# Attention and a routed expert layer on eight cores: another order of the projections, centred down weights, a router in nine steps, and matmuls that nobody reads

**Profile.** The page is one execution under the profiler, slowest core; times in us unless marked ns, Lnnn a source line. Parts: engine busy times, 40 slices in busy tenths (PEclk is TensorE's granted clock), DMA queues, the critical chain, the costliest instruction groups (busy, mean ns, idle before and its releaser), DMA issues.

```text
span 181.2 us, 3535 instructions; the slowest of 8 cores (178.4 to 181.2 us)
## 1 busy us (share of the span) xinstructions
PE 150.4 (83%) x1320; PEld 100.0 (55%) x1320; DVE 116.0 (64%) x309; ACT 78.5 (43%) x150; POOL 46.2 (26%) x110
## 2 busy tenths in 40 slices
PE   0468998904299999988999999999998899999564
PEld 0367986802166756765665556555655566665512
DVE  4698366892057497488779999989993311313871
ACT  2315656643031321241117574757678665760110
POOL 4545424983020000000001322222232540240200
PEclk9999999995559999999999999999999999999755
DMA  6899345686581164275346318000000000000003
GB/s 151 228 304 277 106 127 150 168 176 198 119 227 45 37 159 93 56 208 162 56 58 109 115 49 309 0 5 1 4 4 1 4 2 4 0 4 0 0 2 116
DMA packets 15929, 17.36 MB, mean 96 GB/s; under 512 B 2656, under 2 KB 12384, under 8 KB 15656
## 3 DMA queue, kind: packets, MB, share of 16 engines
q1 hardware_dynamic: 15912, 17.14, 35.7%
HBM read 7.93 MB, written 0.52 MB: 47 GB/s over the span
## 4 chain that ended last, share of the span: by engine, by line
PE 54%; DVE 19%; ACT 9%; SPq 5%; DMA 4%; issue 4%; POOL 3%; ACTq 0%; DVEq 0%
PE banks L989 11%; PE banks L934 10%; PE banks L1038 10%; PE banks L1023 7%; PE banks L993 6%; DVE junk L730 5%; PE banks L1046 4%; DMA ks<-in_x 3%; DVE rest L776 3%; SPq L398 3%; DVE split L783 2%; ACT split L544 2%; ACT split L550 2%; DVE mx L733 2%; ACT pt L627 2%
## 5 line engine op out<-in xcount | busy, mean ns | idle before, releaser
L627 ACT ACTIVATE pt<-banks 128x512 f32<-128x512 f32 (+3 forms) x72 | 40.6, 599 | 19.4 <-PE banks L1023 18.7
L730 DVE CUSTOM_DVE_ANT_0 junk<-banks,strip 128x512 bf16<-128x512 f32 x64 | 42.7, 686 | 4.5 <-PE banks L934 4.4
L934 PE MATMUL banks<-ks,qs 96*128 96x512 bf16 x96 | 36.3, 394 | 7.6 <-DMA qs<-split 5.5
L503 POOL TENSOR_SCALAR_AFFINE_SELECT pt<-pt 32x128 f32<-32x128 f32 x64 | 19.5, 309 | 86.4 <-ACT pt L627 85.4
L1023 PE MATMUL banks<-qs,ks 106*128 106x128 bf16 (+7 forms) x288 | 27.1, 219 | 1.5 <-ACT pt L627 1.3
L1023 PEld LDWEIGHTS banks<-qs,ks 106*128 106x128 bf16 x288 | 20.3, 98 | 11.1 <-ACT pt L627 3.6
L1038 PE MATMUL banks<-pt,vg 128*32 128x128 f32 (+7 forms) x576 | 23.4, 279 | 0.5 <-POOL pt L503 0.4
L733 DVE TENSOR_REDUCE mx<-banks 128x1 f32<-128x512 f32 x32 | 22.0, 687 | 1.9 <-PE banks L934 1.9
L934 PEld LDWEIGHTS banks<-ks,qs 96*128 96x128 bf16 x96 | 9.2, 98 | 24.8 <-issue 14.9
L783 DVE TENSOR_TENSOR split<-rest,split 128x512 bf16<-128x512 f32 (+1 forms) x12 | 11.1, 921 | 12.6 <-ACT split L550 12.2
L989 PE MATMUL banks<-wv_hi,xT_hi 128*128 128x512 f32 x32 | 13.3, 524 | 4.7 <-POOL wv_lo L480 4.7
(11 more groups left out here) (96 smaller groups left out, 200.1 us busy)
## 6 DMA issues: line engine op xcount, KB each, us to landing
ks<-split SPq DMA_DIRECT2D x48, 128.0 KB, 2.4
ks<-in_x SPq DMA_DIRECT2D x8, 256.0 KB, 6.5
qs<-split SPq DMA_DIRECT2D x24, 64.0 KB, 2.0
ks<-in_wk SPq DMA_DIRECT2D x4, 256.0 KB, 6.6
ks<-in_wq SPq DMA_DIRECT2D x4, 256.0 KB, 6.0
ks<-in_wv SPq DMA_DIRECT2D x1, 1024.0 KB, 11.1
wo_sb<-in_wo SPq DMA_DIRECT2D x1, 1024.0 KB, 6.8
ks<-k_rows SPq DMA_DIRECT2D x4, 160.0 KB
```

The lines of the kernel that those rows point to most:

```text
L503: pool.affine_select(out=blk, in_=blk, compare_op=ALU.is_ge, fill=0.0, base=0, pattern=[[0, HG], [1, OWN]], channel_multiplier=-1).then_in ...
L627: act.activation(dst, src, ACT.Exp, scale=Q_SCALE).then_inc(s_exp, 1)
L730: dve.tensor_tensor_reduce(junk[:, AT[x] % RING, :], ring_bank(x), strip[:, :], 1.0, LOW, ALU.add, ALU.max, dst).then_inc(s_emptied, 1)
L934: pe.matmul(bank, qs[0:TERMS, t, j, i * P:(i + 1) * P], ks(t)[0:TERMS, j, c * CH:(c + 1) * CH], start=True, stop=True).then_inc(s_filled, 1)
```

**Old kernel.**

- time, median of 3 runs: 182.79 us (182.54 to 183.35)
- the profiled execution: 182.91 us; span of its slowest core 181.2 us
- granted TensorE clock, mean of that core: 0.932 of full speed
- PE busy: 150.4 us (83%)
- DVE busy: 116.0 us (64%)
- ACT busy: 78.5 us (43%)
- POOL busy: 46.2 us (26%)
- L730, a max unit with the strip: x64, 686 ns each
- L733, a max unit without it: x32, 687 ns each

**Computes.**

```
h = layernorm(x)                                # x: 2 x 1024 x 512
q, k, v = h @ Wq.T + bq, h @ Wk.T + bk, h @ Wv.T + bv    # 32 heads of 16
att = softmax(where(causal, q @ k.T / sqrt(16), -inf)) @ v
x = x + att @ Wo.T + bo
g = layernorm(x)
logits = g @ router_w.T + router_b              # 8 experts
gates = the two largest of softmax(logits), divided by their sum; 0 elsewhere
down = einsum('nd,erd->ner', g, A)              # 8 experts of rank 16
out = x + 0.5 * einsum('ner,eor->no', down * gates, Bm)
```

**Modification.** The projections take a new order: four of v follow the first seven of k and q, and the rest of q is spread between the others. The max units start two projections later (`ROOMS`), and the DMA queue gives the moves of the first heads precedence. Some normalisations and the transposes of x change places and engines, and all projections but one take the low part of x before the low part of w. The means are no longer subtracted from x2: the down weights are centred instead (`means_of_down`, `centre_down`, both in the last round), so that x2 is transposed uncentred, in two halves. The router has nine steps in place of fourteen. The down product and the router of tile 0 move into the last round of attention, and TensorE gets 20 matmuls of the identity ahead of the projections, and 18 and 4 near the end, that nobody reads.

```diff
@@ -58,9 +58,9 @@
-PROJ = [("k", 0, 0), ("k", 1, 0), ("k", 2, 0), ("k", 0, 1), ("q", 0, 0), ("k", 1, 1), ("q", 1, 0),
-        ("v", 0, 0), ("v", 1, 0), ("k", 2, 1), ("q", 2, 0), ("v", 2, 0), ("v", 3, 0),
-        ("k", 3, 0), ("k", 3, 1), ("q", 3, 0), ("v", 4, 0), ("v", 5, 0), ("v", 6, 0), ("v", 7, 0)]
+PROJ = [("k", 0, 0), ("k", 1, 0), ("k", 2, 0), ("k", 0, 1), ("q", 0, 0), ("k", 2, 1), ("k", 1, 1),
+        ("v", 0, 0), ("v", 1, 0), ("v", 2, 0), ("v", 3, 0), ("q", 1, 0), ("v", 4, 0), ("q", 2, 0),
+        ("k", 3, 0), ("v", 5, 0), ("v", 6, 0), ("q", 3, 0), ("v", 7, 0), ("k", 3, 1)]
 NPROJ = len(PROJ)
 CUTS = [u for u in range(NPROJ) if PROJ[u][0] != "v"]
...
@@ -69,21 +69,28 @@
 SB = 5
 TPC = CH // P
-TILES_BEFORE = {0: range(0, 3), 1: range(TPC, TPC + 2), 2: range(TPC + 2, TT)}
+TILES_AT = {(0, 0): (0, 1), (0, 4): (2,), (0, 8): (3,), (0, 16): (4,), (1, 2): (5,), (1, 11): (6,), (2, 9): (7,)}
 X_BANKS = (0, 1, 6, 7)
 XB = len(X_BANKS)
-ACT_NORMS = TPC
-PIECES = [("k", 0), ("k", 1), ("k", 2), ("q", 0), ("q", 1), ("k", 3), ("q", 2), ("q", 3)]
-PLACES = (0, 1, 2, 3, 0, 1, 3, 0)
+ACT_NORMS = (4, 5, 6, 7)
+DVE_NORMS = tuple(i for i in range(TT) if i not in ACT_NORMS)
+X_LOW_LAST = (2,)
+PIECES = [("k", 0), ("k", 1), ("k", 2), ("q", 0), ("q", 1), ("q", 2), ("k", 3), ("q", 3)]
+PLACES = (0, 1, 2, 3, 0, 3, 2, 1)
 STAGE = 4
-CUT_AFTER = {2: [("wv", 0)], 3: [("w", 4), ("wv", 1)], 4: [("wv", 2)], 5: [("w", 5), ("wv", 3)], 6: [("w", 6), ("w", 7)]}
+CUT_AFTER = {2: [("wv", 0), ("wv", 1)], 3: [("w", 4)], 4: [("wv", 2), ("wv", 3)], 10: [("w", 5)], 12: [("w", 6)],
+             15: [("w", 7)]}
...
@@ -400,29 +423,24 @@
                             sp.dma_start(qs[term:TERMS:NTERMS, t, :, :], split[:, b, part, 0:NQ]).then_inc(s_moved[b], 16)
             load_weight(4)
-            for n, u in enumerate(CUTS):
-                if n == 1:
-                    load_weight(5)
-                if n == 2:
-                    sp.wait_ge(s_xh, ACT_NORMS)
-                    sp.wait_ge(s_xh_late, TT - ACT_NORMS)
-                if n == 3:
-                    load_weight(6)
-                if n == 5:
-                    load_weight(7)
-                if PROJ[u][:2] == ("k", 3) and PROJ[u][2] == 0:
-                    sp.wait_ge(s_whi, len(PIECES))
-                    sp.wait_ge(s_wlo, len(PIECES))
-                    sp.wait_ge(s_vhi, KC)
-                    sp.wait_ge(s_vlo, KC)
-                move_parts(u)
-                if n == 7:
-                    sp.wait_ge(s_pool, POOL_CONSTS - 2)
-                    sp.wait_ge(s_masks, 2)
-                    mask_rows(0)
+            move_parts(0)
+            move_parts(1)
+            move_parts(3)
+            move_parts(4)
+            load_weight(5)
+            load_weight(6)
+            move_parts(2)
+            move_parts(6)
+            move_parts(5)
+            move_parts(7)
+            load_weight(7)
+            move_parts(8)
+            sp.wait_ge(s_pool, POOL_CONSTS - 2)
+            sp.wait_ge(s_masks, 2)
+            mask_rows(0)
             load_max_rows(sp, 0)
+            for n in range(9, NSPLIT):
+                move_parts(n)
             for t in range(1, NT):
                 mask_rows(t)
...
@@ -784,39 +807,50 @@
...
                     empty(x)
+            def centre_down():
+                dve.wait_ge(s_wmean, 1)
+                dve.tensor_tensor(out=down_c[:, :, :], in0=banks[:, LATE_BANK + 2, 0:ER + E].unsqueeze(1).to_broadcast([P, KC, ER + E]),
+                                  in1=down_sb[:, :, :], op=ALU.subtract).then_inc(s_down, 1)
+                dve.wait_ge(s_small, SMALL)
+                dve.tensor_scalar(minus_rb[:, :], rb_row[:, :], -1.0, None, ALU.mult).then_inc(s_mrb, 1)
             def second_norm(i):
-                dve.wait_ge(s_wo_done, i + 1)
-                dve.tensor_tensor(out=x2[:, i, :], in0=banks[:, LATE_BANK + 2 * i, :], in1=xq_sb[:, i, :],
-                                  op=ALU.add).then_inc(s_x2, 1)
-                dve.wait_ge(s_x2, i + 1)
-                m = TT + i
-                moments(x2[:, i, :], m)
-                dve.wait_ge(s_aggr, m + 1)
-                dve.tensor_scalar(x2h[:, i, :], x2[:, i, :], ln_mv[:, m, 0:1], None, ALU.subtract).then_inc(s_x2h, 1)
+                for h in range(2):
+                    c = slice(h * 2 * P, (h + 1) * 2 * P)
+                    dve.wait_ge(s_wo_done, i + 1)
+                    dve.tensor_tensor(out=x2[:, i, c], in0=banks[:, LATE_BANK + 2 * i, c], in1=xq_sb[:, i, c],
+                                      op=ALU.add).then_inc(s_x2, 1)
+                dve.wait_ge(s_x2, 2 * i + 2)
+                moments(x2[:, i, :], TT + i)
             def router(i):
-                logits, first, shifted, expd, hot, others, second, chosen, gates = (rt[:, n, i, :] for n in range(9))
-                big, m1, e2, m2, total, inverse = (rs[:, n, i:i + 1] for n in range(6))
+                logits, expd, top, rest, chosen = (rt[:, n, i, :] for n in range(5))
+                least, total, inverse = (rs[:, n, i:i + 1] for n in range(3))
                 late = banks[:, LATE_BANK + 2 * i, :]
                 deviation = ln_rstd[:, TT + i:TT + i + 1]
                 done = i * ROUTER_OPS
...
@@ -824,41 +858,29 @@
                 def after(n):
                     dve.wait_ge(s_rt, done + n)
-                dve.wait_ge(s_small, SMALL)
+                dve.wait_ge(s_mrb, 1)
                 dve.wait_ge(s_h, i + 1)
                 dve.wait_ge(s_rstd, inverted(TT + i))
-                dve.scalar_tensor_tensor(out=logits, in0=late[:, ER:ER + E], scalar=deviation, in1=rb_row[:, :],
+                dve.scalar_tensor_tensor(out=logits, in0=late[:, ER:ER + E], scalar=deviation, in1=minus_rb[:, :],
                                          op0=ALU.mult, op1=ALU.add).then_inc(s_rt, 1)
                 after(1)
-                dve.tensor_reduce(big, logits, AX.X, ALU.max).then_inc(s_rt, 1)
-                after(2)
-                dve.scalar_tensor_tensor(out=first, in0=logits, scalar=big, in1=rank[:, :], op0=ALU.is_equal, op1=ALU.mult).then_inc(s_rt, 1)
-                dve.tensor_scalar(shifted, logits, big, None, ALU.subtract).then_inc(s_rt, 1)
-                after(3)
-                dve.tensor_reduce(m1, first, AX.X, ALU.max).then_inc(s_rt, 1)
+                dve.tensor_reduce(least, logits, AX.X, ALU.min).then_inc(s_rt, 1)
+                dve.tensor_scalar(hs[:, i, :], late[:, 0:ER], deviation, -LORA_SCALE, ALU.mult, ALU.mult).then_inc(s_rt, 1)
+                dve.wait_ge(s_re, i + 1)
+                dve.max(top, expd).then_inc(s_rt, 1)
+                after(4)
+                dve.tensor_copy(pick[:, i, 0:2], top[:, 0:2]).then_inc(s_rt, 1)
+                dve.tensor_tensor(out=total, in0=top[:, 0:1], in1=top[:, 1:2], op=ALU.add).then_inc(s_rt, 1)
                 after(5)
-                dve.tensor_scalar(hot, first, m1, None, ALU.is_equal).then_inc(s_rt, 1)
-                dve.wait_ge(s_re, i + 1)
-                dve.scalar_tensor_tensor(out=others, in0=first, scalar=m1, in1=expd, op0=ALU.not_equal, op1=ALU.mult).then_inc(s_rt, 1)
+                dve.match_replace(rest, pick[:, i, :], expd, 0.0).then_inc(s_rt, 1)
+                after(6)
+                dve.reciprocal(inverse, total).then_inc(s_rt, 1)
                 after(7)
-                dve.tensor_reduce(e2, others, AX.X, ALU.max).then_inc(s_rt, 1)
-                after(8)
-                dve.scalar_tensor_tensor(out=second, in0=others, scalar=e2, in1=rank[:, :], op0=ALU.is_equal, op1=ALU.mult).then_inc(s_rt, 1)
+                dve.tensor_tensor(out=chosen, in0=expd, in1=rest, op=ALU.subtract).then_inc(s_rt, 1)
                 after(9)
-                dve.tensor_reduce(m2, second, AX.X, ALU.max).then_inc(s_rt, 1)
-                after(10)
-                dve.scalar_tensor_tensor(out=hot, in0=second, scalar=m2, in1=hot, op0=ALU.is_equal, op1=ALU.max).then_inc(s_rt, 1)
-                after(11)
-                dve.tensor_tensor_reduce(chosen, hot, expd, 1.0, 0.0, ALU.mult, ALU.add, total).then_inc(s_rt, 1)
-                after(12)
-                dve.reciprocal(inverse, total).then_inc(s_rt, 1)
-                dve.tensor_scalar(gates, chosen, deviation, LORA_SCALE, ALU.mult, ALU.mult).then_inc(s_rt, 1)
-                after(14)
                 dve.scalar_tensor_tensor(out=hw[:, i, :].rearrange("p (e r) -> p e r", e=E),
-                                         in0=late[:, 0:ER].rearrange("p (e r) -> p e r", e=E), scalar=inverse,
-                                         in1=gates.unsqueeze(2).to_broadcast([P, E, R]), op0=ALU.mult,
+                                         in0=hs[:, i, :].rearrange("p (e r) -> p e r", e=E), scalar=inverse,
+                                         in1=chosen.unsqueeze(2).to_broadcast([P, E, R]), op0=ALU.mult,
                                          op1=ALU.mult).then_inc(s_hw, 1)
             def finish(n):
...
@@ -875,13 +897,16 @@
```

(156 more changed lines are left out.)

18 lines of the change are left out of this document (8 added, 10 removed).

**Predicted.** It took a TensorE hole at 36 to 48 us and its low clock to bind the projections, and TensorE to bind attention. 182.8 - 10.5 + 1.5 - 4, rounded to 169.5 us; range 164 to 175.

**Effect.** The edit saved 6.4% of the run time.

| | before | after |
|---|---|---|
| time, median (range) | 182.66 us (182.52 to 183.35) | 171.64 us (170.24 to 175.30) |
| the profiled execution / span of its slowest core | 182.91 / 181.2 us | 170.72 / 168.7 us |

The ratio is 0.936 (95% interval 0.925 to 0.947). The execution of 175.30 us counts as slow: it is in the median and not in the ratio.

The account below looks back on a forecast made before the run.

Parts of the forecast that it names:

- About 10.5 us off the projections: Projections: filling TensorE's idle stretch from 36 to 48 us with four v projections saves about 10.5 us, net of new waits.
- 9.5 us of idle time: Projections, 36 to 48 us: v projections that need no stack give back about 9.5 us of TensorE idling.
- 3 us for new waits on VectorE: Projections: max units and cuts must fit behind a start at about 44 us; TensorE waits on the ring, 3 us back.
- 4 us for the low clock: Projections: with TensorE kept at work and at its upper clock, perhaps 4 us of slow matmuls are saved.
- The attention rounds hardly change: Attention rounds: bound by TensorE, they hardly change and only gain added work, near 1.5 us.
- its strongest case for a slower kernel: Moves or VectorE starve TensorE, last k's cuts delay attention, identity matmuls stretch the tail: 184.5 us; slower by over 0.5%: 0.03.
- 1.5 us more in attention for the means and the down product: Attention rounds: the means of down and the down product of tile 0 move in, adding near 1.5 us.
- The end, 4 us net: Tail, 166.4 to 181.2 us: 5 us saved by centring, router, transposes and clock, less 1 us for identity matmuls.
- 1 us for their overhang: Tail: the 18 identity matmuls outlast the router, costing 1 us.

**Why the prediction came out right in its total, and where its steps missed.**

**The main cause.** The time fell because TensorE no longer stood idle in the middle of the projections. Before, it worked 2.5 of the 12 us from 36 to 48 us; after, 12.0 of 12. The first half of the change alone (order of projections, normalisations, weight cuts, max units and moves) took 172.97 us, 0.945 of before; the last part alone (centred down weights, router, identity matmuls at the end) took 181.63 us, 0.9945. By these ratios the parts are worth 10.1 and 1.0 us, 11.1 of the 11.7 us that the whole ratio of 0.936 stands for, and the rest is within the intervals.

In both kernels the eighth projection is the first of v, and TensorE comes to it at about 36 us. Before, it waits there until 41.20 us for the v weights, and does only four v matmuls before the first max unit (a score matmul whose row maxima VectorE takes), which waits until 48.78 us for the stack of moved keys and queries. After, the v weights are there, 26 v matmuls of 5.9 us stand ahead of the first max unit, and that starts at 41.73 us without a wait. Three things come together here. The v weights came earlier because their last cuts on ScalarE and GpSimd stand ahead of those of a later weight: they are done at 34.94 us and not at 41.06. With the load of that later weight moved back, its cut held up the last v cut, and TensorE waited 11.65 us. The max units come two projections later. And the stack was moved earlier. The order of the moves among themselves is not what did that: with their old order put back the first half still took 173.94 us, 0.947 of before, and the last move of that stack was issued by 40.2 us (47.2 before). The earlier cuts, and the weight loads that no longer stand among the moves, are left as reasons. The three were not run apart; how the 10 us divide among them stays open.

**The total.** 169.5 us was forecast, with a range of 164 to 175; 171.64 us was measured. The terms add up to 169.8. In the traces they are 10.5 - 1.5 + 4, 13.0 us, and the spans differ by 12.5; but of the parts, attention begins 6.5 us earlier than forecast and the rounds lose 6.6 us by the start of round 1 that were not forecast. That these two cancel is luck.

**About 10.5 us off the projections: too small.** Attention begins 17.0 us earlier (96.06 to 79.06 us). The sum had 9.5 us of idle time and 4 us of slow matmuls, less 3 us for new waits on VectorE. The two waits are gone and were 10.3 us (4.72 and 5.54). The v matmuls that ran at the low clock until 54.5 us are some 3.5 us shorter: 15 of them and three max units took 7.7 us, and at 0.227 us each, the pace of the kernel after, with 0.25 for a max unit, they take 4.2. The 3 us for VectorE are the term that was wrong in its place: between the first max unit and 79 us TensorE waits only 0.17 and 0.51 us for it, and 1.9 us more at the seam, the passage from the projections to attention, below. Two gains were not in the sum: the first seven projections end 0.6 us earlier though one of q has been exchanged for one of k, which is twice as long (2.7 against 1.4 us), so 1.9 us; and about 1.3 us is left, of which 0.8 are shorter waits on the rest of the way (TensorE idle for 1.64 us from 57 to 96 us before, 0.83 from 48 to 79 us after). One step brought nothing: the forecast let the passes ask for the low part of wv last, but that part is whole 0.9 us before the first v matmul starts.

**4 us for the low clock: nearly its size, but no cause by itself.** With 45 identity matmuls put into the two waits of the kernel before the granted clock was 1.00 from 36 to 57 us, where it had been 0.50 from 42 to 54, and the kernel took 183.05 us, ratio 1.001. The faster matmuls ended in a wait for VectorE, which waited for ScalarE, which waited for the load of a weight of q. The v matmuls ahead of the wait for the stack gained nothing by their pace either, as the stack came no earlier. So the 3.5 us count only together with an order that has these waits out of the way, as the new one has. The Trainium skill, on the page "TensorE: Matmul & The Clock Gate", in the section "Terms", puts the penalty of a low clock at the time spent at it times the missing share. By that rule the 12 us at 0.50 would be an estimated 6 us; the run with the higher clock shows none of them in its time, and the measurement decides.

**"The attention rounds hardly change": wrong, and the largest miss.** Of the 17.0 us, 6.6 were gone when round 1 began. The last projection is now a k projection, and its cuts fall on VectorE at the moment when the scores begin: the first group of round 0 takes 12.8 us where it took 7.9. VectorE has no backlog there: it stands idle for 2.69 us until ScalarE has its part of that cut, and the max units behind it in its list wait too. TensorE waits 1.28 and 0.62 us for VectorE on every core, and behind these waits the granted clock of seven of the eight cores falls to 0.52 to 0.74 (82 to 88 us). Two cores of the same execution show what the clock is worth there (columns: us, PE, PEld, DVE, ACT and POOL busy with their instructions, granted clock, DMA share, GB/s); the first line is core 0, the second core 6, the slowest.

```profile
82.00:88.00 6.00, 5.33 (x61) 2.75 (x61) 5.68 (x19) 3.16 (x5) 1.62 (x6) 1.00 0.61 124
...
82.00:88.00 6.00, 5.34 (x31) 2.32 (x32) 4.18 (x12) 2.41 (x4) 1.21 (x4) 0.56 0.61 132
```

Equally busy, core 6 gets through 31 matmuls where core 0 gets through 61. Core 0 needs 10.4 us for the group, core 6 12.8, core 0's span is 165.6 us and core 6's 168.7. So of the 4.9 us that the group lost on core 6, 2.5 are lost at the upper clock too, in and around the waits, and 2.4 go with the low clock: here, where TensorE bounds, it does cost. With the last k exchanged with the last v the group took 7.9 to 8.0 us on all eight cores of the one execution that was traced, and the waits, 1.23 and 0.53 us, lay in the last v; the time of that kernel is not settled (168.41 us once, 171.5 to 172.2 three times). The rest of the loss, 1.6 us from the second group to round 1, contains the wait of 1.47 us for row maxima that come by DMA. The forecast had named the cuts that stand right before attention, but in the wrong place: in its strongest case for a slower kernel, and not as a term of the sum.

**1.5 us more in attention for the means and the down product: right.** In the run of the last part alone, and in the kernel after, the stretch from the middle of round 1 to the last output product grew by 1.3 us.

**The end, 4 us net: somewhat too large.** It shrank from 14.8 to 11.7 us, 3.1 us. The higher clock came (second down product 1.09 us for 2.18) and the router steps went. The mis-sized term is the identity matmuls. I took 1 us for their overhang; the 18 outlast the router by 1.6 us, and the 4 behind them stand in the chain for 0.9 more, so 2.5: in the run of the last part alone the two groups are 4.9 us of the chain that ended last. Without them the other terms come to 5.6 us where I had 5. A kernel without them was not run, so whether fewer would keep the clock stays open. Together with the 1.3 us of work moved ahead, the last part is worth 1.0 us by its times (1.7 us by two single traces) and not the 2.5 that my two terms gave.

**What to carry to other kernels.**

When an engine waits for data that takes a detour (a cut on two engines, a DMA, a second wait), look for work of the same engine that doesn't need the detour and put it there; the gain stops at the next seam, so ask what stands right behind the last piece of the detour. A stretch at the low clock is worth money only if TensorE sets the pace in it: see what the next wait behind it is before counting it. Matmuls that nobody reads are instructions in order like any other; size them by the shortest time that the wait takes, and look whether they appear in the chain that ended last.

**What the runs showed of the hardware that I had not expected.**

The granted clock in the records is not the whole story at the start of a program. From 0 to 12 us it is 1.00 in both kernels, yet the first eight transposes of x took 2.02 us before and 1.04 us after, where 20 identity matmuls ran ahead of them. Those matmuls took 7.39 us, 0.37 us each, against 0.23 us each for the 18 near the end. The timeline of PE of the kernel after:

```profile
1.98 7.39 PE L921 MATMUL banks<-ident 128*128 128x128 f32 x40 [1.98 <-POOL ident_b L470]
9.21 1.04 PE L925 MATMUL banks<-ident,xh 128*128 128x128 f32 x8
11.60 0.71 PE L1023 MATMUL banks<-xT_hi,w_hi 128*128 128x256 f32 x4 [1.35 <-ACT xT_hi L538]
```

These are the times that go with a low clock and a high one elsewhere in these traces, with the records at 1.00 throughout. Nor did the 20 matmuls keep the clock up: on four of the eight cores of the kernel after, the granted clock from 12 to 21 us is 0.62 to 0.81, where it is 1.00 on all eight of the kernel before. The Trainium skill, on the page "TensorE: Matmul & The Clock Gate", in the section "Seeing it yourself", warns that the clock events in a trace are not fully to be trusted; these rows agree. The 20 matmuls also push the first transposes back: they start at 9.21 us, and at 6.43 us in the first half without them, and the first max unit comes 1.4 us later (41.73 against 40.35 us). Round 1 starts at the same 101.8 us in both; on these two cores the delay is lost in the wait for the row maxima, 4.00 us in the one and 1.47 us in the other. On the mean of the eight cores it starts at 99.9 us with them and at 99.8 without. A kernel that differs in these 20 alone was not run.
